# Graph attention in a four-part GNN kernel: one walk over the edges per layer in place of logits, softmax and sums one after the other

## The chip, the cores and the metric

The kernel runs on one core of one Trainium2 chip, as one program. The metric is the device time of one execution in microseconds (us). Every number below comes from the timed runs, from the profile of one execution, or is worked out from them. The engines are TensorE (PE, its weight loads PEld), VectorE (DVE), ScalarE (ACT), GpSimd (POOL) and SyncE (SP); the last three also issue DMAs.

## The reference

A graph has 3125 nodes with 32 features and 100,000 edges sorted by destination. Four parts follow each other, each with a residual and a layer norm: a transformer attention, a relational layer, three smoothing steps, and a graph attention (GATv2) of three layers with 8 heads. The change is in the last part. One layer of it is

```
xl = (x @ Wl + bl).reshape(n, H, C)          # H = 8 heads, C = 32
xr = (x @ Wr + br).reshape(n, H, C)
e = leaky_relu(xl[src] + xr[dst], 0.2)
logits = einsum('ehc,hc->eh', e, att)
m = segment_max(logits, dst)                 # per node and head
p = exp(logits - m[dst])
denom = segment_sum(p, dst)
out = segment_sum(xl[src] * (p / denom[dst])[:, :, None], dst).mean(axis=1) + bias
```

over the edges and one loop edge per node, then a batch norm.

## The kernel before, in words

The edges, in order of destination, are cut into G = 220 groups of 512 (K = 4 chunks of 128 edges, one edge of each chunk per partition). A group belongs to one block of 128 nodes. Where a block ends inside 512 edges, these 512 are walked again for the next block, so the 220 groups read only EG = 196 different sets of gathered rows. Four groups make a turn of the loops (RING = 4), so there are 55 turns.

One attention layer (`attention`) runs stage after stage, with a barrier in between:

- `tables` multiplies the node features by Wl (a table row of 296 floats per node goes to DRAM: 256 products, 8 linear logit terms, the 32 features) and by Wr (kept on chip as `m.R`).
- `logits` walks the groups. POOL gathers the 512 source rows of a group with four indirect DMAs (`gather`, line 620) into a ring of four slots. SP loads the group's one-hot matrix (256 KB, line 924). PE multiplies it by the block's rows (line 859); for one of the four chunks (PE_ADDS = 1) PE also adds the gathered rows by an identity matmul (line 861). DVE adds the other three chunks (line 736), takes max and weight (739, 745), copies the linear term (742), sums over 32 channels (721) and joins the two terms (710). SP stores the logits, and the 32 source features of each edge (line 942), to DRAM.
- `softmax_parts` loads all logits with consecutive edges along a partition, finds the maximum of each node with 32 scans of 880 steps (lines 1014, 1037: forward and back, with a carry between partitions through PE at 1061 to 1064), subtracts it, takes the exponential, and stores weights and maxima to DRAM.
- `weighted_sums` walks the groups again. SP loads features and one-hot matrix, DVE multiplies weights and features (line 1150), ACT copies three small columns (1169, 1173), PE sums per node with four matmuls of 273 columns (1196), DVE adds the result to the block's accumulator (`add_up`, line 671).
- `attention_out` and `batch_normalised` finish the layer.

The order of the work on each engine is written out in the code; engines meet only at semaphores. Each engine works its own instructions in order, so a waiting instruction holds all behind it on that engine. POOL counts a gathered group as landed (line 597) only when it comes past that wait, ahead of the next group's fourth gather.

## Time and profile before

| | us |
|---|---|
| median of 3 timed runs (9754.84 to 9772.41) | 9762.08 |
| span of the profiled execution | 9784.7 |
| the three attention layers from the first gathered row to the last sum | 4836.1 |
| one layer: logits | 1032.5 |
| one layer: softmax, with the loads behind it | 105.6 |
| one layer: weighted sums | 474.3 |
| the relational walk, in another part of the kernel | 1081.6 |

The profile has no time for the execution other than its span. A row of a table of windows reads: stretch, length, then busy time and number of instructions for PE, PEld, DVE, ACT and POOL, TensorE's granted clock as a share of its full speed, the busy share of the DMA engines, and GB/s. A row of grouped lines reads: line, engine, operation, destination <- source, shape, count, then total busy time and mean ns of one, then the idle time in front of them and what ended it. A row of the timeline reads: start, duration, engine, line, operation. Each fp32 matmul of the code is two instructions in the trace.

### The profile page before, as it was taken

How to read it: one execution, taken by the hardware profiler on the slowest of the kernel's cores; microseconds unless marked ns; L12 is line 12 of the kernel's file. 1: busy time of each engine (PE TensorE's matmuls, PEld its weight loads, DVE VectorE, ACT ScalarE, POOL GpSimd, SP SyncE). 2: the span in 40 equal slices, each digit the busy share in tenths (PEclk: the TensorE clock that was granted, in tenths of full speed). 3: DMA queues.
4: the chain of work that ended last, by engine and by line, in shares of the span. 5: the costliest groups of instructions: out<-in, count | busy, mean ns of one | idle time of the engine just before them, and what ended most of it. 6: DMA issues, size and time to landing. Idle time of an engine off the chain costs nothing. (4 is left out here: it accounts for less than half of the span.)

```text
span 9784.7 us, 183231 instructions
## 1 busy us (share of the span) xinstructions
PE 7267.9 (74%) x30867; PEld 5487.5 (56%) x30868; DVE 6309.0 (64%) x11370; ACT 907.5 (9%) x3742; POOL 4750.2 (49%) x5670
## 2 busy tenths in 40 slices
PE   1899969899997777756666639866663986666388
PEld 1899969788884334313444427644442774444266
DVE  1333356688865777701777867667786776778777
ACT  0222211100010000001000002200000220000012
POOL 0777610477644888800777710077771006777200
PEclk9999999899988999965888869788896987889698
DMA  9444445455531333384777756367775636777564
GB/s 43 112 120 121 118 138 188 118 156 153 152 107 59 108 108 108 114 318 176 185 189 191 195 135 171 104 180 188 192 197 138 168 113 169 189 190 197 140 167 122
DMA packets 1717751, 1476.66 MB, mean 151 GB/s; under 512 B 951333, under 2 KB 1311774, under 8 KB 1717140
## 3 DMA queue, kind: packets, MB, share of 16 engines
q1 hardware_dynamic: 1427508, 891.54, 35.0%
q0 software_dynamic: 163424, 409.43, 16.6%
q10 hardware_dynamic: 126720, 174.54, 4.9%
q8 instruction: 42, 0.69, 0.0%
q14 instruction: 57, 0.47, 0.0%
HBM read 1110.02 MB, written 364.81 MB: 151 GB/s over the span
## 5 line engine op out<-in xcount | busy, mean ns | idle before, releaser
L620 POOL DMA_INDIRECT gx<-table_g,gi x2352 | 2227.6, 947 | 799.2 <-issue 642.7
L859 PE MATMUL ps<-rows,oh 128*128 x5280 | 1728.4, 467 | 1070.5 <-POOLq L597 651.9
L859 PEld LDWEIGHTS ps<-rows,oh 128*128 128x128 f32 x5280 | 1113.2, 227 | 1657.1 <-POOLq L597 855.0
L1196 PE MATMUL ps<-work,oh 128*128 128x273 f32 (+1 forms) x7040 | 1662.8, 405 | 296.5 <-DVE work L1150 251.1
L1196 PEld LDWEIGHTS ps<-work,oh 128*128 128x128 f32 x7040 | 1360.4, 228 | 597.8 <-issue 220.7
L593 POOL COPY gi<-src_i 128x16 int32 (+1 forms) x250 | 51.2, 205 | 2322.5 <-ACTq L694 1669.5
L1150 DVE TENSOR_TENSOR work<-rows,xl 128x1024 f32<-128x1024 f32 (+1 forms) x880 | 872.7, 992 | 473.0 <-PE ps L1196 272.8
L736 DVE TENSOR_TENSOR work<-gx,ps 128x768 f32<-128x768 f32 x660 | 629.9, 954 | 688.5 <-PE ps L861 610.5
L1657 POOL TENSOR_SCALAR oh<-gx,lin 128x196 f32<-128x196 f32 x1176 | 906.2, 785 | 81.7 <-POOL lin L1653 81.2
L1382 PE MATMUL ps<-work,oh 128*128 128x272 f32 x3520 | 861.9, 398 | 45.5 <-issue 32.8
L620 POOL DMA_INDIRECT gx<-table_r,gi x784 | 742.5, 947 | 309.6 <-issue 195.6
L620 POOL DMA_INDIRECT gx<-table_t,gi x784 | 741.0, 945 | 268.7 <-issue 217.9
L1668 PE MATMUL ps<-oh 128*128 128x196 f32 x2352 | 680.2, 371 | 229.1 <-POOL oh L1657 202.8
L721 DVE TENSOR_REDUCE red<-work 128x32 f32<-128x1024 f32 x660 | 800.7, 1213 | 0.0
L1382 PEld LDWEIGHTS ps<-work,oh 128*128 128x128 f32 x3520 | 652.6, 190 | 180.2 <-issue 55.4
L1668 PEld LDWEIGHTS ps<-oh 128*128 128x128 f32 x2352 | 350.8, 188 | 657.9 <-DVE big L1628 482.2
L1628 DVE SCALAR_TENSOR_TENSOR big<-big,gx,ps 128x196 f32<-128x196 f32 x1176 | 492.2, 419 | 240.9 <-PE ps L1668 219.7
L745 DVE SCALAR_TENSOR_TENSOR work<-work,ps 128x768 f32<-128x768 f32 x660 | 625.6, 948 | 0.0
L671 DVE TENSOR_TENSOR big<-big,ps 128x273 f32 (+2 forms) x1100 | 486.4, 442 | 105.9 <-issue 72.0
L1324 DVE TENSOR_TENSOR work<-ps,gx 128x2048 f32<-128x2048 f32 x220 | 504.0, 2291 | 7.6
L859 PE MATMUL ps<-rows,ohT 128*128 x1760 | 419.1, 402 | 52.0 <-ACT ohT L804 30.5
L861 PE MATMUL ps<-gx,ident 128*128 x1320 | 447.6, 424 | 0.0
(291 smaller groups left out, 7800.1 us busy)
## 6 DMA issues: line engine op xcount, KB each, us to landing
oh<-hot_d SPq DMA_DIRECT2D x880, 256.0 KB, 2.7
oh<-hotT_d SPq DMA_DIRECT2D x660, 256.0 KB, 3.0
dense_d<-big SPq DMA_DIRECT2D x588, 98.0 KB
dense_d<-big ACTq DMA_DIRECT2D x588, 98.0 KB, 1.8
hotT_d<-ohT SPq DMA_DIRECT2D x220, 256.0 KB
hot_d<-oh ACTq DMA_DIRECT2D x220, 256.0 KB, 2.0
ohT<-hotT_d SPq DMA_DIRECT2D x220, 256.0 KB
xs_g<-gx SPq DMA_DIRECT2D x660, 64.0 KB
```

The source lines that it names most:

```text
L620: pool.indirect_dma_start(m.gx[:, u, k, 0:w], None, table, bass.IndirectOffsetOnAxis(m.gi[:, odd, u * K + k:u * K + k + 1].bitcast(U32), 0 ...
L721: nc.vector.tensor_reduce(m.red[:, half, :], prod(half).rearrange("p (k c) -> p k c", c=dh), AX.X, ALU.add).then_inc(s("reduced"), 1)
L736: nc.vector.tensor_tensor(tiles[:, 0:apart, :], rows[:, 0:apart, 0:cols], sums[:, 0:apart, :], ALU.add).then_inc(s("summed"), 1)
L745: nc.vector.scalar_tensor_tensor(out=tiles[:, 0:apart, :], in0=tiles[:, 0:apart, :], scalar=0.0, in1=att.to_broadcast([P, apart, cols]), o ...
L859: ins = nc.tensor.matmul(to, turned, rows, start=True, stop=not adds)
L1150: nc.vector.tensor_tensor(o, p, x, ALU.mult).then_inc(s("rhs"), 1)
L1196: ins = nc.tensor.matmul(sums(u), m.oh[:, u, k, :], rhs(u % 2)[:, k, :], start=(k == 0), stop=(k == K - 1))
L1324: nc.vector.tensor_tensor(rhs(half)[:, :, 0:NBASE * D].rearrange("p k (b c) -> p k b c", b=NBASE), scales[:, half, :, :].unsqueeze(3).to_b ...
L1382: ins = nc.tensor.matmul(m.psA[:, half, n * 512:n * 512 + ACC1 // 2], m.oh[:, slot, k, :], rhs(half)[:, k, n * ACC1 // 2:(n + 1) * ACC1 // 2],
L1628: nc.vector.scalar_tensor_tensor(out=sums[:, u, :], in0=sums[:, before(u), :], scalar=m.v_keep[:, bass.ds(v, 1)], in1=m.ps[:, u, 0:HIS], o ...
L1657: nc.gpsimd.tensor_scalar(his[:, u, :], m.hi_no[:, :], numbers[:, u:u + 1], None, ALU.is_equal).then_inc(s("high"), 1)
L1668: nc.tensor.matmul(m.ps[:, u, 0:HIS], spots[:, u, :], his[:, u, :], start=True, stop=True).then_inc(s("made"), 1)
```

## The change

`logits`, `softmax_parts` and `weighted_sums` of the three layers become one stage, `attention_walk`. (The transformer part keeps the old stages.) It has 55 turns of logits and, ten turns behind, 55 turns of sums, so 65 turns in all. The turns are cut into seven parts of eight turns (the last has seven), each with a softmax of its own. When a part's logits are stored, ACT loads them back (4 KB per partition), DVE runs the scans (128 steps each) at the start of the turn after, ACT takes the exponential and stores, and loads weights and maxima in edge order for the sums. A node whose edges lie in two parts has two maxima: at the start of a part's sums DVE sets the block's accumulator aside (`hold`), and one part later joins the two halves by the larger maximum (`join`). The gathered features stay on chip in a ring of eleven turns, copied by ACT, and are no longer stored to DRAM and read back. PE adds two of the four chunks (NEAR = 2) with one identity matmul of 512 columns. The linear term becomes a 33rd channel of the sum, so lines 742 and 710 go; to keep the scale, `att` is multiplied by 0.8 beforehand. The stage that marks where runs of equal destinations begin (`runs`) is run a second time, by parts. The row of ones that `tables` needs is set by POOL at the start of each `tables`, since its memory is shared now.

```diff
+TURNS = G // RING
+SPAN = 8
+PARTS = [(b, min(b + SPAN, TURNS)) for b in range(0, TURNS, SPAN)]
+LAG = SPAN + 2
+XTURNS = 11
+NEAR = 2
...
+def attention_walk(nc, m, name, layer):
...
+            def products(i, u):
...
+                dve.wait_ge(s("landed"), here[u] + 1)
+                dve.wait_ge(s("projected"), g + 1)
+                need(dve, s("logits"), g - 1)
+                nc.vector.tensor_tensor(tiles[:, 0:far], x[:, 0:far], z[:, 0:far], ALU.add).then_inc(s("summed"), 1)
+                nc.vector.scalar_tensor_tensor(out=tiles[:, far:K], in0=z[:, far:K], scalar=0.0,
...
+                nc.vector.scalar_tensor_tensor(out=tiles[:, 0:far], in0=tiles[:, 0:far], scalar=0.0,
...
+            def weigh(i, u, q, wrap):
...
+                dve.wait_ge(s("weights"), 32 * (q + 1))
+                dve.wait_ge(s("kept"), g + 1)
+                need(dve, s("added"), g - 1)
...
+                nc.vector.tensor_tensor(rhs(u % 2)[:, :, 0:cols].rearrange("p k (h c) -> p k h c", h=heads), p, x,
+                                        ALU.mult).then_inc(s("rhs"), 1)
+            def collect(i, u):
...
+                dve.wait_ge(s("added"), g + 1)
+                dve.wait_ge(s("acc"), g + 1)
...
+            def special(t, u):
+                if u:
+                    return
+                if t - 1 in closes:
+                    softmax(closes.index(t - 1))
+                if t - LAG in opens[1:]:
+                    q = opens.index(t - LAG)
+                    collect(t - LAG - 1, RING - 1)
+                    dve.wait_ge(s("acc"), RING * opens[q] + 1)
+                    if q > 1:
+                        join(q - 1)
+                    hold(q)
+            def body(i, u, lo, q):
+                si = i - LAG
+                if lo < TURNS:
+                    products(i, u)
+                if lo >= LAG:
+                    weigh(si, u, q, (lo - LAG) // XTURNS * XTURNS)
+                if lo < TURNS:
+                    if u:
+                        reduce(i, u - 1)
...
+                if lo >= LAG:
+                    if u:
+                        collect(si, u - 1)
...
+        @block.scalar
...
+            def keep(i, u, lo):
...
+                nc.scalar.copy(prod(u % 2)[:, :, :, D], rows[:, :, cols:cols + heads]).then_inc(s("lin"), 1)
...
+                nc.scalar.copy(kept_x(i - lo // XTURNS * XTURNS, u), rows[:, :, cols + heads:w]).then_inc(s("kept"), 1)
...
+        @block.tensor
...
+            def project(i, u):
...
+                need(pe, s("products"), g - 1)
...
+                for k in range(K):
+                    near = k >= far
+                    ins = nc.tensor.matmul(to[:, k * cols:(k + 1) * cols], m.oh[:, u, k, :], rows,
+                                           start=not near or k == far, stop=not near)
+                pe.wait_ge(s("landed"), eg + 1)
+                ins = nc.tensor.matmul(to[:, far * cols:K * cols].rearrange("p (k c) -> p k c", k=NEAR), m.ident[:, :],
+                                       rows_at(m, eg)[:, far:K, 0:cols], start=False, stop=True)
...
+            def body(i, u, lo, q):
+                if lo < TURNS and not (lo == TURNS - 1 and u == RING - 1):
+                    if u < RING - 1:
+                        project(i, u + 1)
+                    else:
+                        project(i + 1, 0)
+                if lo >= LAG:
+                    add(i - LAG, u)
...
+    with nc.cleanup_on_exit():
+        runs(nc, m, "parts", PARTS, False)
     for l in range(3):
...
-            logits(nc, m, name, H3, W3, l)
-            softmax_parts(nc, m, name, H3)
-            weighted_sums(nc, m, name, H3, ACC3)
+            attention_walk(nc, m, name, l)
```

VectorE before, one group in the loop of the logits (736 adds, 739 and 745 max and weight, 742 linear term, 721 sum over channels, 710 join of both):

```order
L736 TENSOR_TENSOR work<-gx,ps 128x768
L739 SCALAR_TENSOR_TENSOR work<-ps,att 128x256
L742 ISA
L742 COPY lin<-gx 128x32
L745 SCALAR_TENSOR_TENSOR work<-work,ps 128x768
L721 TENSOR_REDUCE red<-work 128x32
L710 SCALAR_TENSOR_TENSOR lg<-red,lin 128x32
```

and one group in the loop of the sums, some time later (658 reads the block's number, 671 adds to the accumulator):

```order
L1150 TENSOR_TENSOR work<-rows,xl 128x4x256
L658 ISA
L658 TENSOR_LOAD blk_i
L658 ISA x2
L671 ISA
L671 TENSOR_TENSOR big<-big,ps 128x273
```

VectorE now, one group in the loop of the walk (1354, 1355, 1359 are `products`, 1371 `weigh`, 1336 `reduce`, 703 and 1380 `collect`):

```order
L1354 TENSOR_TENSOR work<-gx,ps 128x16x32
L1355 SCALAR_TENSOR_TENSOR work<-ps,att 128x16x32
L1359 SCALAR_TENSOR_TENSOR work<-work,ps 128x16x32
L1371 TENSOR_TENSOR work<-spare,big 128x4x256
L1336 TENSOR_REDUCE lg<-work 128x32
L703 TENSOR_LOAD blk_i
L703 ISA x2
L1380 ISA
L1380 TENSOR_TENSOR big<-big,ps 128x273
```

The sums of the group ten turns back stand between the products of this group and the channel sum of the group before it.

TensorE now, one group in the same loop (1573 and 1574 read the block's and the gathered slot's number, 1581 and 1584 are `project`, 1599 is `add`):

```order
L1573 TENSOR_LOAD blk_i
L1573 ISA x2
L1574 TENSOR_LOAD eg_i
L1574 ISA x2
L1581 ISA
L1581 MATMUL ps<-rows,oh 128x256 x4
L1583 REGISTER_ALU
L1584 REGISTER_ALU
L1584 ISA
L1584 MATMUL ps<-gx,ident 128x512
L1599 MATMUL ps<-work,ohT 128x273 x4
```

The projection of the next group and the sums of an old one take turns on TensorE, in this order.

## Rows read from the trace of the kernel before

**Rows 1.** Windows: the three attention layers, first gathered row to last sum, added up

```profile
sum 4836.10, PE 3321.99 PEld 2383.76 DVE 3637.47 ACT 311.47 POOL 2275.58; mean PE 1107.33 PEld 794.59 DVE 1212.49 ACT 103.82 POOL 758.53
```

**Rows 2.** Windows: logits, softmax, sums of the first layer; the relational walk

```profile
4638.80:5671.30 1032.50, 681.74 (x2200) 470.27 (x2200) 783.86 (x1321) 0.00 (x0) 752.82 (x834) 0.86 0.73 189
5671.30:5776.90 105.60, 1.71 (x6) 0.54 (x6) 82.47 (x59) 7.96 (x5) 0.02 (x1) 0.50 0.25 103
5776.90:6251.20 474.30, 426.39 (x1760) 327.20 (x1760) 345.89 (x439) 95.80 (x660) 5.76 (x1) 0.94 0.67 167
1796.10:2877.70 1081.60, 1034.10 (x5280) 881.71 (x5280) 910.51 (x1540) 91.61 (x441) 750.92 (x832) 0.99 0.53 150
```

**Rows 3.** Grouped lines, logits of the first layer

```profile
L620 POOL DMA_INDIRECT gx<-table_g,gi x784 | 742.6, 947 | 267.8 <-issue 215.1 <-DMA gx<-table_g,gi 25.3 <-SPq L909 15.8
...
L721 DVE TENSOR_REDUCE red<-work 128x32 f32<-128x1024 f32 x220 | 266.9, 1213 | 0.0
L736 DVE TENSOR_TENSOR work<-gx,ps 128x768 f32<-128x768 f32 x220 | 210.0, 954 | 230.8 <-PE ps L861 204.0 <-DVE lg L710 26.3 <-POOLq L597 0.6
L745 DVE SCALAR_TENSOR_TENSOR work<-work,ps 128x768 f32<-128x768 f32 x220 | 208.5, 948 | 0.0
L739 DVE SCALAR_TENSOR_TENSOR work<-ps,att 128x256 f32<-128x256 f32 x220 | 91.9, 418 | 0.0
L742 DVE COPY lin<-gx 128x32 f32 x220 | 44.0, 200 | 0.0
L710 DVE SCALAR_TENSOR_TENSOR lg<-red,lin 128x32 f32<-128x32 f32 x220 | 42.6, 194 | 17.8 <-DVE red L721 0.2
```

**Rows 4.** Timeline of POOL, one gather in the logits

```profile
5210.39 0.95 POOL L620 DMA_INDIRECT gx<-table_g,gi  x1 [0.30 <-issue]
```

**Rows 5.** Timeline of VectorE, two groups of the logits without a wait

```profile
5393.98 0.95 DVE L736 TENSOR_TENSOR work<-gx,ps 128x768 f32<-128x768 f32 x1 [0.29 <-DVE lg L710]
...
5397.86 0.95 DVE L736 TENSOR_TENSOR work<-gx,ps 128x768 f32<-128x768 f32 x1 [0.29 <-DVE lg L710]
```

**Rows 6.** Grouped lines, sums of the first layer

```profile
L1196 PE MATMUL ps<-work,oh 128*128 128x273 f32 x1760 | 426.4, 404 | 86.7 <-DVE work L1150 86.7
...
L1150 DVE TENSOR_TENSOR work<-rows,xl 128x1024 f32<-128x1024 f32 x220 | 269.4, 1225 | 133.9 <-PE ps L1196 78.5 <-DMA xl<-xs_g 55.4
L671 DVE TENSOR_TENSOR big<-big,ps 128x273 f32 x219 | 94.7, 432 | 0.3 <-PE ps L1196 0.3
```

**Rows 7.** Timeline of TensorE, sums of the first layer

```profile
5998.81 9.36 PE L1196 MATMUL ps<-work,oh 128*128 128x273 f32 x39
```

**Rows 8.** Timeline of VectorE, the carry inside the softmax

```profile
5699.71 0.17 DVE L1018 COPY c<-big 128x8 f32<-128x8 f32 x1
5699.79 1.06 DVE L1019 TENSOR_REDUCE c<-new_seg 128x1 f32<-128x880 f32 x1
...
5702.31 0.41 DVE L1025 TENSOR_TENSOR_SCAN r<-r 8x128 f32<-8x128 f32 x1
...
5703.60 2.05 DVE L1037 TENSOR_TENSOR_SCAN big<-new_seg,c,big 128x880 f32<-128x880 f32 x1
```

**Rows 9.** Grouped lines of VectorE, the first 40 groups of the logits (4638.8 to 4853.7)

```profile
L736 DVE TENSOR_TENSOR work<-gx,ps 128x768 f32<-128x768 f32 x40 | 38.2, 955 | 69.7 <-PE ps L861 69.1 <-DVE lg L710 0.6
```

**Rows 10.** DMA issues: softmax results loaded in edge order (KB, us to landing)

```profile
big<-max_g SPq DMA_DIRECT2D x3, 832.0 KB, 14.1
```

**Rows 11.** Timeline, the stage that marks the runs, and the start of the next

```profile
161.52 1.30 SPq L451 DMA_DIRECT2D big<-key_d  x3
...
173.53 15.65 SPq L457 DMA_DIRECT2D last_t<-last_d  x1
...
208.82 1.41 PEld L497 LDWEIGHTS ps<-ident,X 128*32 128x32 f32 x8 [164.55 <-issue]
```

**Rows 12.** Grouped lines, the relational walk

```profile
L620 POOL DMA_INDIRECT gx<-table_r,gi x783 | 741.5, 947 | 308.8 <-issue 195.6 <-DVE work L1324 80.0 <-DMA gx<-table_r,gi 33.2
...
L1299 DVE TENSOR_TENSOR work<-gx,last_t 128x128 f32 x208 | 61.1, 294 | 0.0
```

More of the change, by code:

```diff
@@ L128, in allocate @@
     m.Z = sb("Z", [P, NB, D])
-    m.XT = sb("XT", [D + 1, NP])
+    m.zeros = m.Z[:, :, :].rearrange("p b d -> p (b d)")[:, 0:ACC3]
     rows = sb("rows", [P, max(NB * ROW3, G * K * H3)])
@@ L139, in allocate @@
     m.maxima = m.big[:, NB * ACC3:NB * ACC3 + G * K * H3]
+    at = NB * ACC3
+    m.x_kept = m.big[:, at:at + XTURNS * RING * K * D].rearrange("p (n k d) -> p n k d", k=K, d=D)
+    at += XTURNS * RING * K * D
+    m.held = m.big[:, at:at + ACC3]
+    at += ACC3
+    m.join = m.big[:, at:at + 8 * H3].rearrange("p (n h) -> p n h", h=H3)
+    at += 8 * H3
+    m.F_part = m.big[:, at:at + SPAN * RING * K * H3]
     at = DENSE_AT + 4 * VISITS
@@ L157, in allocate @@
     m.lg = sb("lg", [P, RING, K * H3])
-    m.xl = sb("xl", [P, RING, K, D])
     m.a1 = sb("a1", [P, 2, 4, K])
@@ L441, in _, with runs, per_run @@
             sp.wait_ge(s("src"), 16)
-    prev, own, nxt_k, f1, f2 = (b[:, n * RUN:(n + 1) * RUN] for n in range(5))
+    runs(nc, m, "all", [(0, TURNS)], True)
+def runs(nc, m, tag, spans, first_time):
+    prev, own, nxt_k, f1, f2 = (m.big[:, n * RUN:(n + 1) * RUN] for n in range(5))
+    def per_run(t):
+        return [(slice(16 * b, 16 * e), t[b * RING * GE:e * RING * GE].rearrange("(p f) -> p f", p=P))
+                for b, e in spans]
+    n_out = 2 if first_time else 1
     with ExitStack() as ctx:
-        s = Stage(nc, "runs")
+        s = Stage(nc, f"runs_{tag}")
         block = ctx.enter_context(nc.Block())
@@ L450, in _ @@
             for n, t in enumerate((prev, own, nxt_k)):
-                sp.dma_start(t, m.key_d[n:n + SL].rearrange("(p f) -> p f", p=P)).then_inc(s("keys"), 16)
+                for cols, keys in per_run(m.key_d[n:n + SL]):
+                    sp.dma_start(t[:, cols], keys).then_inc(s("keys"), 16)
             sp.wait_ge(s("flags"), 1)
-            for t, d in ((f1, m.first_d), (f2, m.last_d)):
-                sp.dma_start(d.rearrange("(p f) -> p f", p=P), t).then_inc(s("out"), 16)
-            sp.wait_ge(s("out"), 32)
-            for t, d in ((m.first_t, m.first_d), (m.last_t, m.last_d)):
+            for t, d in ((f1, m.first_d), (f2, m.last_d))[:n_out]:
+                for cols, flags in per_run(d):
+                    sp.dma_start(flags, t[:, cols]).then_inc(s("out"), 16)
+            sp.wait_ge(s("out"), 16 * n_out * len(spans))
+            for t, d in ((m.first_t, m.first_d), (m.last_t, m.last_d))[:n_out]:
                 sp.dma_start(t[:, :, :], d.rearrange("(g p k) -> p g k", p=P, k=K)).then_inc(s("in"), 16)
-            sp.wait_ge(s("in"), 32)
+            sp.wait_ge(s("in"), 16 * n_out)
         @block.vector
         def _(dve):
-            dve.wait_ge(s("keys"), 48)
-            nc.vector.tensor_tensor(f1, own, prev, ALU.not_equal)
+            dve.wait_ge(s("keys"), 48 * len(spans))
+            nc.vector.tensor_tensor(f1, own, prev, ALU.not_equal).then_inc(s("begins"), 1)
+            dve.wait_ge(s("begins"), 1)
+            for b, _ in spans:
+                nc.vector.memset(f1[0:1, 16 * b:16 * b + 1], 1.0).then_inc(s("begins"), 1)
+            dve.wait_ge(s("begins"), 1 + len(spans))
             nc.vector.tensor_tensor(f2, own, nxt_k, ALU.not_equal).then_inc(s("flags"), 1)
+            nc.vector.tensor_scalar(m.new_seg[:, :], f1, -BIG, None, ALU.mult)
             dve.wait_ge(s("flags"), 1)
-            nc.vector.tensor_scalar(m.new_seg[:, :], f1, -BIG, None, ALU.mult)
             nc.vector.tensor_scalar(m.end_seg[:, :], f2, -BIG, None, ALU.mult)
@@ L499, in _ @@
             turn(0)
+            pe.wait_ge(s("ones_row"), 1)
             for b in range(NB):
@@ L507, in _ @@
                                      stop=True).then_inc(s(f"made_{read}"), 1)
+        @block.gpsimd
+        def _(pool):
+            nc.gpsimd.memset(m.XT[D:D + 1, :], 1.0).then_inc(s("ones_row"), 1)
         @block.scalar
@@ L1834, in self_logits @@
     dve.wait_ge(s("self_logits"), len(steps))
-    nc.vector.tensor_tensor(m.self3[:, :, :], m.self3[:, :, :], m.R[:, :, W3:ROW3], ALU.subtract)
+    nc.vector.scalar_tensor_tensor(out=m.self3[:, :, :], in0=m.self3[:, :, :], scalar=1.0 / (1.0 - LEAK),
+                                   in1=m.R[:, :, W3:ROW3], op0=ALU.mult, op1=ALU.subtract)
 def attention_out(nc, m, l):
```

327 lines of the change are left out of this document (324 added, 3 removed).

## The prediction

> **What bounds the kernel now.** I read the windows first, since a busy share over the whole span mixes stages. The three attention layers take 4836.1 us of the span of 9784.7, 1612 each [rows 1]. In them no engine is full: VectorE is busy 1212 of 1612 us, TensorE 1107, POOL 759. By stage the reader sees why [rows 2]: in the logits POOL is busy 753 of 1032.5 us, in the softmax VectorE has 82 of 105.6 us and the other engines have next to nothing, in the sums TensorE has 426 of 474.3. Then I read each stage's grouped lines for what one group of 512 edges costs, and the timelines for the pace of an engine that does not wait.
>
> The logits go at POOL's pace. A gather takes 0.95 us and 0.30 more before the next [rows 4]; 784 of them are 980 us of 1032.5, and most of the idle time in front of them is "issue", not a wait for another engine [rows 3]. VectorE waits 204 us for line 861, that is, for the gathered rows [rows 3]; when it does not, a group takes it 3.88 us (5393.98 to 5397.86) [rows 5], against 4.69 on average (1032.5/220). The sums go at TensorE's pace: 39 matmul instructions in 9.36 us are 0.240 us each, eight of them 1.92 us a group [rows 7], and the stage takes 474.3/220 = 2.16.
>
> **What the change makes of a layer.** The gathers, the 220 groups, the projections and the sums stay; the three waits for a whole stage go, and the work of both loops lies side by side. So I ask for each engine what a group costs when logits and sums run together.
>
> VectorE. Its 256 and 768 column instructions take 418 and about 950 ns [rows 3], 1.04 ns a column; the three parts of `products` are 512 columns each, so 0.684 us each and 2.05 together. `reduce` has a 33rd channel: 1.213 + 32 x 0.00104 = 1.25 us. `weigh` is line 1150 (1.225), `collect` line 671 (0.432) [rows 6]. The copy at 742 and the join at 710 (0.200 + 0.194) go [rows 3]. Sum: 4.96 us a group. In the loop of before the durations add to 0.954 + 0.418 + 0.200 + 0.948 + 1.213 + 0.194 = 3.93 and the pace without a wait is 3.88, so durations end to end are a fair price for VectorE.
>
> TensorE. A matmul instruction of 256 columns is 0.240 x 256/273 = 0.225 us. `project` has eight, plus one pair of 512 columns (four more): 2.70. `add` has eight at 0.240: 1.92. Sum 4.62 us at the granted clock of the sums, 0.94 [rows 2].
>
> POOL. 1032.5/196 = 5.27 us for a set of gathered rows, as before; 220 groups read 196 sets, so 4.69 a group on average, but early groups share hardly any: the first 40 take 4853.7 - 4638.8 = 214.9 us, 5.37 each [rows 2, 9], and the 180 later ones (1032.5 - 214.9)/180 = 4.54.
>
> In the 45 turns that have both logits and sums VectorE is therefore the longest at 4.96, with TensorE close at 4.62. What comes on top I take from the two stages that one engine paces: the sums take 474.3 for 426.4 of TensorE, the relational walk 1081.6 for 1034.1 [rows 2], 0.22 us a group in both. A further 0.1 is for the reading of four slot numbers per turn, which had the 1.21 us of line 721 to hide behind and now has the 0.43 of `collect`. I take 5.3 us; the floor is 4.96. The ceiling is worked out below, at the slow case. DMA does not come into it: its share was 0.73 in 4.69 us and 0.67 in 2.16 [rows 2], together 4.87 us of work a group, of which the stored and reloaded features go; below 5.3 even with them.
>
> A layer, in order:
> - Turns 0 to 9, logits alone: 214.9 us, POOL's pace. The first softmax falls into turn 9 and stops VectorE for 21.8 (next item). POOL goes on meanwhile, up to four sets ahead; VectorE then needs 2.05 + 1.25 = 3.3 us for a group instead of 5.3, so four groups give back 8. Cost 14, together 229.
> - A softmax of a part, on VectorE: 32 scans of 128 steps at 0.41 (the one scan of 128 steps in the trace), 13.1. The carry, twice: 5703.60 - 5699.71 = 3.89, less 0.78 for a minimum over 128 values instead of 880, 3.1 each [rows 8]. Two instructions of 1024 columns, 1.2 each. Sum 21.8 us. (Scans at 880 steps are 2.05, so 0.30 for 128 by proportion: 18.2 is the lower end.) TensorE has nothing to do meanwhile and its clock is at half after such a pause (0.50 in the softmax of before [rows 2]); one group at half clock is 4.6 us more, of which some is hidden: 3. So 24.8, and there are five in the steady part: 124.
> - 180 groups at 5.3: 954.
> - Five boundaries of parts: VectorE waits for the last sums (1 us), sets the block aside (two instructions like line 671, 1 us), and in four of them joins: 17 small steps at 0.27 us (172 ns plus the step to the next, [rows 8]) and a turn through ACT, 5.5 us. Together 32.
> - Turns 55 to 64, sums alone: 40 x 2.16 = 86, the last softmax 22 with nothing beside it, a last boundary and the last join 14. Together 122.
> Sum 229 + 124 + 954 + 32 + 122 = 1461 us against 1612: 151 less per layer, 453 for three.
>
> The loads of weights and maxima I cost at nothing: 832 KB took 14.1 us to land [rows 10], a part has 512 KB, and from the end of the softmax to the first use there are four groups, 21 us. If they are late by 10 us each time, that is 7 x 10 x 3 = 210 us. The one-hot loads on SP stand behind a wait for the channel sum, but are issued a full group ahead.
>
> Added outside: the second `runs`. The first takes 208.8 - 161.5 = 47 us [rows 11]; the new one loads 21 pieces (0.43 us of issue each, 9.0 instead of 1.3) and writes and reloads one flag instead of two (the second reload held SP 15.65), so 47 + 8 - 15 = 40. The row of ones in `tables`: POOL needs 5.76 us for 6825 columns [rows 2], so 2.7 for 3200, partly beside the first transposes; between 0 and 2.7 five times, I take 6 in all.
>
> Net 453 - 46 = 407 us less: 9784.7 - 407 = 9378 in the profiled execution. The median of the runs lies 22.6 us below that execution, so **9355**.
>
> **The rivals.**
> A, VectorE keeps its 4.96 without any gap: 180 x 0.34 = 61 us a layer, 184 in all: 9171. For it: in the logits the pace without a wait was below the sum of durations. Against: TensorE at 4.62 leaves little room.
>
> B, the gather and `weigh` get in each other's way. `weigh` is the only large VectorE instruction of the walk with both inputs in SBUF, and in before it never ran beside gathers. If each `weigh` holds POOL for its 1.225 us, a set needs 5.27 + 1.225 x 180/156 = 6.68 us (156 sets remain after the first 40), 1043 us instead of 954: 89 x 3 = 266 more, 9621. Against it: in the relational walk line 1299 has two SBUF inputs too, 208 of them at 294 ns beside gathers that stay at 947 ns, the figure of the logits [rows 3, 12]; but it is short. The Trainium skill, "SBUF — State Buffer", section "SBUF: two separate sides", says that VectorE and GpSimd share a port pair that one holds for a whole instruction, and that two SBUF inputs on VectorE count only against a GpSimd operation that reads SBUF. The trace of line 1299 shows no such hold on the gathers.
>
> C, slower. The walk ties VectorE and TensorE together with two buffers each way: projection to products, products to the next projection, weigh to add, add to collect. If TensorE's clock falls, it becomes the longest, and since the pauses of VectorE then make TensorE's own pauses, it stays low. Break-even: 1612 - 46/3 = 1597, less the 507 us outside the steady part, over 180 groups is 6.05 us. TensorE reaches that, with 0.22 on top, at 4.62 x 0.94 / 5.83 = 0.74 of its clock. At 0.70 the pace is 6.42, a layer 1663, the kernel 9762 + 3 x 51 + 46 = 9961. For it: in the logits, where TensorE had long pauses, the clock was 0.86 [rows 2]. Against: even 0.86 gives 5.27, and with a busy share of 90% (sums) and 96% (relational walk) it was 0.94 and 0.99.
>
> That the change only moves the wait, with POOL pacing all, would need sets of more than 5.3 x 180/156 = 6.1 us, which is rival B.
>
> **How the numbers follow.** Forecast 0.61, A 0.12, B 0.14, C 0.11, and 0.02 for landing between. The range 9160 to 9670 holds the forecast with late loads (9355 + 210), A and B; it leaves out C and the worse half of what surrounds B. A change of 0.2%, 20 us, is what the runs can tell apart here (they spread by 18). Faster 0.87, same 0.02, slower 0.11.
>
> **What would show it.** In a walk's windows VectorE is busy over 85% in turns 10 to 54 and POOL's idle time ends on VectorE's or ACT's release of a slot, no longer on issue. A turn is near 21 us there. A softmax takes VectorE 20 to 25 us and appears seven times. TensorE's clock is 0.9 or more. I am wrong if VectorE's idle time in these turns is over 1 us a group, ended by TensorE or by a landing; if gathers last longer than 0.95 us beside `weigh`; or if the wait for weights in front of `weigh` is over 10 us each time.

## The result: 9171 us, and the profile after

The changed kernel takes 9170.78 us (median of 4 runs, 9152.16 to 9177.58), the kernel before beside it 9761.59. The ratio is 0.9388, with a 95% interval of 0.9371 to 0.9404: 591 us less, where the forecast was 407 less. One of the four runs of e1 below (14783 us, granted clock 0.48 where its others have 0.89) fell into a slower state of the chip and is left out of its median. The profiled execution has a span of 9163.4 us against 9784.7, so 621 less, and the windows say where. The three walks, first gathered row to last sum (columns: us, busy time of each engine):

```profile
sum 4183.00, PE 3293.05 PEld 2350.47 DVE 3446.10 ACT 635.03 POOL 2576.30; mean PE 1097.68 PEld 783.49 DVE 1148.70 ACT 211.68 POOL 858.76
```

That is 653.1 us less than [rows 1], 217.7 a layer. Outside the walks 32 us are added: the second marking of runs puts 39 between the end of the smoothing and the first gather (102.4 us, 63.4 before), and its first 21 loads hold SP's queue for 9.8 us, about as long as was forecast (9.0). Against the 39 stand 17 from a stage that the change doesn't touch, the filling of the dense layers' tables, which took 1077 us here and 1094 in the profile of before, and between 1074 and 1094 in those of the experiments; some 10 more are added in small amounts elsewhere, 3 of them between the layers.

```profile
4566.71 9.83 SPq L486 DMA_DIRECT2D big<-key_d  x21
```

VectorE and TensorE have about the busy time that they had, and POOL has 100 us a layer more, for the same 784 gathers. The walk of the first layer in its three parts, turns 0 to 9, 10 to 54 and 55 to 64 (columns: us, then PE, weight loads, DVE, ACT, POOL, the granted clock, DMA share, GB/s):

```profile
4667.40:4896.90 229.50, 150.03 (x416) 87.79 (x416) 144.76 (x214) 21.14 (x82) 162.28 (x180) 0.84 0.63 172
4896.90:5922.00 1025.10, 858.07 (x3255) 634.18 (x3256) 914.83 (x1401) 172.36 (x912) 693.26 (x655) 0.92 0.72 200
5922.00:6062.70 140.70, 90.12 (x332) 62.67 (x331) 89.21 (x163) 18.07 (x120) 0.00 (x0) 0.89 0.35 90
```

In the middle part VectorE is busy for 89% of the time. Its timeline there, one group and the start of the next, where nothing makes it wait:

```profile
5300.16 0.68 DVE L1354 TENSOR_TENSOR work<-gx,ps 128x512 f32<-128x512 f32 x1
5300.75 0.69 DVE L1355 SCALAR_TENSOR_TENSOR work<-ps,att 128x512 f32<-128x512 f32 x1
5301.35 0.68 DVE L1359 SCALAR_TENSOR_TENSOR work<-work,ps 128x512 f32<-128x512 f32 x1
5301.95 1.22 DVE L1371 TENSOR_TENSOR work<-spare,big 128x1024 f32 x1
5303.08 1.25 DVE L1336 TENSOR_REDUCE lg<-work 128x32 f32<-128x1056 f32 x1
5304.25 0.43 DVE L1380 TENSOR_TENSOR big<-big,ps 128x273 f32 x1
5304.63 0.69 DVE L1354 TENSOR_TENSOR work<-gx,ps 128x512 f32<-128x512 f32 x1
```

The durations are those of the forecast, 4.95 us together. But the next group starts after 4.47: each instruction begins before the recorded end of the one in front of it, 0.083 us for five of the six steps (the median over the walks, with next to no spread) and 0.05 for the step to the next group. A turn of four such groups lasts 18.0 to 18.2 us, from the start of its first add (line 1354) to that of the next turn; I call it quiet. Of the 34 plain turns of the middle part (no softmax, no border of parts in them) 20 last 17.9 to 19.0 us; the others last 19.7 to 23, most of them in the first half, and the mean is 19.3.

POOL's rows show what may make them longer; e5 below tests it. First all gathers of the middle part, then three in a row at the time of the group above (its weighting runs from 5301.95 to 5303.17):

```profile
L665 POOL DMA_INDIRECT gx<-table_g,gi x617 | 682.1, 1105 | 321.5 <-issue 167.1 <-ACT big L1513 73.8 <-DVE work L1355 47.6
```
```profile
5301.20 0.95 POOL L665 DMA_INDIRECT gx<-table_g,gi  x1 [0.30 <-issue]
5302.46 1.53 POOL L665 DMA_INDIRECT gx<-table_g,gi  x1 [0.30 <-issue]
5304.29 0.95 POOL L665 DMA_INDIRECT gx<-table_g,gi  x1 [0.30 <-issue]
```

The first gather began before the weighting and is not touched. The second began inside it and ends at 5303.99, 0.82 us after the weighting's end. So it is throughout: of the 2352 gathers of the walks those that meet no weighting take 956 ns on average; one that starts in a weighting with more than about 0.13 us to run ends 0.82 us after it, whenever it began, up to 2.0 us long; one that began before the weighting, or in its first 0.04 us (eight did), takes its 0.95. The weighting takes 1.22 either way. All gathers together last 2533 us against 2228 at [rows 3]'s 947 ns.

Where a part of the edges ends and the next begins, VectorE's row has gaps. Here the border in turn 34: the last collect in its usual place, the old part's last collect, the first step of the join, the last of the hold, the next group:

```profile
5453.83 0.43 DVE L1380 TENSOR_TENSOR big<-big,ps 128x273 f32 x1
5457.67 0.44 DVE L1380 TENSOR_TENSOR big<-big,ps 128x273 f32 x1 [3.42 <-PE ps L1599]
5458.92 0.15 DVE L1390 TENSOR_SCALAR big<-big 128x1 f32 x1 [0.81 <-DVE big L1380]
...
5464.51 0.30 DVE L1409 COPY big<-Z 128x273 f32 x1
5466.73 0.69 DVE L1354 TENSOR_TENSOR work<-gx,ps 128x512 f32<-128x512 f32 x1 [1.91 <-issue]
```

### The profile page after: what moved, and what is told of

The parts are those of the page before. It is cut to its first block and busy times, and to the rows that moved or that the text cites. A ratio compares the mean times of both kernels' runs of the same rounds, so it can differ in the third digit from the quotient of the medians.

```text
span 9163.4 us, 175178 instructions
## 1 busy us (share of the span) xinstructions
PE 7233.7 (79%) x30975; PEld 5480.4 (60%) x30976; DVE 6143.6 (67%) x11256; ACT 1230.9 (13%) x5089; POOL 5051.3 (55%) x5672
## 3 DMA queue, kind: packets, MB, share of 16 engines
q1 hardware_dynamic: 928212, 753.13, 28.8%
q0 software_dynamic: 163424, 409.43, 18.3%
## 5 line engine op out<-in xcount | busy, mean ns | idle before, releaser
L665 POOL DMA_INDIRECT gx<-table_g,gi x2352 | 2533.0, 1077 | 1145.8 <-issue 638.8
L1599 PE MATMUL ps<-work,ohT 128*128 128x273 f32 x5280 | 1417.4, 414 | 288.2 <-DVE work L1371 138.5
L1599 PEld LDWEIGHTS ps<-work,ohT 128*128 128x128 f32 x5280 | 1040.2, 200 | 796.1 <-issue 508.4
L1581 PE MATMUL ps<-rows,oh 128*128 x5280 | 1366.5, 405 | 156.9 <-issue 84.0
L1336 DVE TENSOR_REDUCE lg<-work 128x32 f32<-128x1056 f32 x660 | 821.8, 1245 | 0.0
L1371 DVE TENSOR_TENSOR work<-spare,big 128x1024 f32<-128x1024 f32 (+1 forms) x660 | 804.9, 1220 | 7.0 <-issue 6.8
L1354 DVE TENSOR_TENSOR work<-gx,ps 128x512 f32<-128x512 f32 x660 | 453.9, 688 | 465.9 <-PE ps L1584 409.0
L1852 PEld LDWEIGHTS ps<-work,oh 128*128 128x128 f32 x3520 | 652.7, 190 | 178.3 <-issue 52.1
L2105 DVE TENSOR_SCALAR oh<-iota_row,big 128x128 f32<-128x128 f32 x1176 | 486.6, 414 | 38.4 <-PE ps L2138 0.2
L1355 DVE SCALAR_TENSOR_TENSOR work<-ps,att 128x512 f32<-128x512 f32 x660 | 451.5, 684 | 0.0
```

The source lines that it names most:

```text
L665: pool.indirect_dma_start(m.gx[:, u, k, 0:w], None, table, bass.IndirectOffsetOnAxis(m.gi[:, odd, u * K + k:u * K + k + 1].bitcast(U32), 0 ...
L1336: nc.vector.tensor_reduce(m.lg[:, u, :], prod(u % 2).rearrange("p k h c -> p (k h) c"), AX.X, ALU.add).then_inc(s("logits"), 1)
L1371: nc.vector.tensor_tensor(rhs(u % 2)[:, :, 0:cols].rearrange("p k (h c) -> p k h c", h=heads), p, x, ALU.mult).then_inc(s("rhs"), 1)
L1581: ins = nc.tensor.matmul(to[:, k * cols:(k + 1) * cols], m.oh[:, u, k, :], rows, start=not near or k == far, stop=not near)
L1599: ins = nc.tensor.matmul(sums(half), m.ohT[:, half, k * P:(k + 1) * P], rhs(half)[:, k, :], start=(k == 0), stop=(k == K - 1))
L1852: ins = nc.tensor.matmul(m.psA[:, half, n * 512:n * 512 + ACC1 // 2], m.oh[:, slot, k, :], rhs(half)[:, k, n * ACC1 // 2:(n + 1) * ACC1 // 2],
```

## Experiments

All are edits of the changed kernel, except e4. Each was timed beside the kernel before, whose median lay between 9757 and 9768 us.

| run | us | ratio to before, 95% | against 9171 |
|---|---|---|---|
| the changed kernel | 9170.8 | 0.9388 (0.9371 to 0.9404) | |
| e1 each VectorE instruction waits | 10266.2 | 1.0503 (1.0478 to 1.0529) | +1095 |
| e9 four of six wait | 9585.1 | 0.9806 (0.9783 to 0.9828) | +414 |
| e2 TensorE adds one chunk | 9216.0 | 0.9436 (0.9420 to 0.9452) | +45 |
| e3 TensorE adds three | 9206.5 | 0.9429 (0.9412 to 0.9445) | +36 |
| e5 weights from PSUM | 9047.6 | 0.9272 (0.9255 to 0.9289) | -123 |
| e11 e5 with one chunk | 9145.6 | 0.9373 (0.9357 to 0.9389) | -25 |
| e6 tail with four buffers | 9114.2 | 0.9338 (0.9314 to 0.9362) | -57 |
| e7 join later | 9090.8 | 0.9320 (0.9298 to 0.9342) | -80 |
| e10 parts of five turns | 9239.4 | 0.9455 (0.9439 to 0.9471) | +69 |
| e8 e5, e6 and e7 | 8939.7 | 0.9159 (0.9141 to 0.9177) | -231 |
| e4 before, two chunks | 9803.6 | 1.0034 (1.0019 to 1.0049) | |

**Does VectorE set the pace, and do its instructions overlap?** e1 makes every VectorE instruction of turns 10 to 54 wait for the one before it; e9 leaves the collect and the next group's add free. (The lines between the waits, and the conditions that keep them to turns 10 to 54, are left out here.)

```diff
+    need(dve, s("acc"), g - RING * LAG)         # before the add; e1 only
     nc.vector.tensor_tensor(tiles[:, 0:far], ...).then_inc(s("summed"), 1)
+    dve.wait_ge(s("summed"), g + 1)             # before the near product
...
+    dve.wait_ge(s("read"), g + 1)               # before the far product
...
+    dve.wait_ge(s("products"), g + RING * LAG + 1)      # before weigh
...
+    dve.wait_ge(s("rhs"), (i - LAG) * RING + u + 1)     # before reduce
...
+    dve.wait_ge(s("logits"), i * RING + u)      # before collect; e1 only
```

> In turns 10 to 54 each VectorE instruction waits for the one before it on the same engine to be done. Theory (VectorE paces the quiet turns, and there an instruction starts about 0.08 us before the recorded end of the one before, so six of them take 4.47 us of time for 4.95 us of durations): the overlap goes, a group takes 4.95 us or more, 5.0 to 5.5 with the semaphore's way, and the 180 groups of a layer cost 90 to 180 us more: 270 to 540 us in all, 9440 to 9710 us. Rival (the recorded ends are late and nothing overlaps, or TensorE or the gathers set the 4.47 us): the six instructions wait for what is done anyway, the quiet turns stay at 18.0 to 18.4 us and the time within 60 us of 9171.

> As e1_own_waits, but only in the chain add, near product, far product, weighting, reduce, whose sequencer work between two instructions is small; the collect and the next group's add stay free. Theory (VectorE's starts overlap the end of the one before): by the starts in e1 the four steps of the chain grow from 0.60, 0.60, 0.60 and 1.13 us to 0.72, 0.79, 0.82 and 1.26, 0.66 us a group, so a quiet turn lasts 20.2 to 20.8 us and the time is 9370 to 9500 us, since turns that gathers pace give part back. Rival (e1's cost was all the sequencer's, which could not read the next registers ahead of a wait): quiet turns of 18.1 to 18.7 us, 9160 to 9220.

Both got slower by far more than the rival allows, so the overlap is real and the waits are not for what is done anyway. That VectorE paces the quiet turns does not follow from these two alone, since waits as dear as these would make it the slowest engine in any case; e2 shows it. Both also went beyond the theory's number: a plain turn takes 28.8 us in e1 and 23.4 in e9 (medians). The rows of e9 show two costs, not one. The end of a turn in it:

```profile
5607.69 0.69 DVE L1354 TENSOR_TENSOR work<-gx,ps 128x512 f32<-128x512 f32 x1
5608.41 0.69 DVE L1357 SCALAR_TENSOR_TENSOR work<-ps,att 128x512 f32<-128x512 f32 x1
5609.21 0.69 DVE L1363 SCALAR_TENSOR_TENSOR work<-work,ps 128x512 f32<-128x512 f32 x1
5610.19 1.23 DVE L1377 TENSOR_TENSOR work<-spare,big 128x1024 f32 x1 [0.30 <-DVE work L1363]
5611.46 1.25 DVE L1336 TENSOR_REDUCE lg<-work 128x32 f32<-128x1056 f32 x1
5612.62 0.43 DVE L1386 TENSOR_TENSOR big<-big,ps 128x273 f32 x1
5614.99 0.69 DVE L1354 TENSOR_TENSOR work<-gx,ps 128x512 f32<-128x512 f32 x1 [1.93 <-issue]
```

Where a wait has nothing behind it but the next instruction (add to near product, weighting to reduce), the start moves from 0.083 before the end to 0.03 after it: 0.60 becomes 0.72, 1.14 becomes 1.26 (medians). That is the overlap by itself, 0.12 to 0.13 us an instruction. Where address registers are computed behind the wait, the step grows more (far product to weighting, 0.60 to 0.98), and at a turn's start, where the next four slot numbers are read, 1.93 us of "issue" appear here: a gap of over 1 us stands at all 102 starts of plain turns in e9 (median 1.8), and at 14 of 102 in the changed kernel. So there the sequencer reads these registers while VectorE works, and a wait on the engine's own last instruction stops it. In e1 the same happens at each collect, which looks up its block: its start moves from 0.083 us before the reduce's end to 0.94 after it (median).

```profile
L1388 DVE TENSOR_TENSOR big<-big,ps 128x273 f32 x114 | 50.2, 440 | 105.2 <-DVE lg L1336 71.6 <-issue 18.3 <-PE ps L1611 14.1
```

So the direction of the theory held; its size missed the sequencer.

**What the second chunk is worth.** e2 and e3 change one number; e3 also splits the identity matmul at the PSUM bank. e4 makes the same choice in the kernel before.

```diff
-NEAR = 2
+NEAR = 1        # e2; NEAR = 3 in e3;  e4: PE_ADDS = 2 in the old logits
```

> TensorE adds one of four chunks again, in the one walk. Theory (VectorE paces): two instructions of two chunks become instructions of three and one of one, a group costs VectorE about 0.27 us more, the quiet turns go from 18.1 to about 19.2 us, and the time rises by 180 x 0.27 x 3 = 146 us to about 9317. Rival (TensorE paces the walk): a group costs TensorE 0.45 us less, the time falls by up to 150 us. Rival (gathers pace most of it): within 30 us of 9171.

> TensorE adds three of four chunks (its identity matmul in two pieces). Theory: VectorE's group falls to about 4.2 us, but TensorE's, 4.6 to 4.8 us by its busy time now, grows by about 0.45 us and becomes the bound: quiet turns of 19.5 to 20.5 us, the time up by 150 to 300 us, 9320 to 9470. Rival (TensorE has more room than its busy time shows and VectorE still paces): quiet turns of 17 us, 9020 to 9050. Rival (gathers pace): within 30 us of 9171.

> One part of the change alone, in the kernel before: TensorE adds two of four chunks in the logits, with softmax and sums as they were. Theory (in the old logits the gathers pace, so VectorE's and TensorE's shares don't set the end): within 30 us of 9762. Rival (the second chunk is worth on its own what it takes off VectorE, 0.27 us in 220 groups of three layers): 9584 us.

VectorE's add, between 5000 and 5900 us of the changed kernel, of e2 and of e3:

```profile
L1354 DVE TENSOR_TENSOR work<-gx,ps 128x512 f32<-128x512 f32 x155 | 106.6, 688 | 62.1 <-PE ps L1584 39.6 <-issue 14.0 <-POOLq L642 5.3
```
```profile
L1354 DVE TENSOR_TENSOR work<-gx,ps 128x768 f32<-128x768 f32 x152 | 145.0, 954 | 40.1 <-PE ps L1584 25.7 <-issue 11.0 <-DVE lg L1336 1.6
```
```profile
L1354 DVE TENSOR_TENSOR work<-gx,ps 128x256 f32<-128x256 f32 x153 | 64.5, 421 | 108.4 <-PE ps L1585 94.1 <-issue 10.4 <-POOLq L642 2.2
```

Quiet turns took 19.15 us in e2 and 19.45 in e3, the first as the theory said, the second at its lower edge: with one chunk VectorE's own work grows by 0.26 a group, with three VectorE waits for TensorE in every group (the last row). TensorE's rows, in a quiet turn of the changed kernel and in one of e3:

```profile
5301.48 1.89 PE L1581 MATMUL ps<-rows,oh 128*128 x8
5303.20 1.02 PE L1584 MATMUL ps<-gx,ident 128*128 x2
5304.06 2.01 PE L1599 MATMUL ps<-work,ohT 128*128 128x273 f32 x8
5305.91 1.89 PE L1581 MATMUL ps<-rows,oh 128*128 x8
```
```profile
5605.75 2.01 PE L1600 MATMUL ps<-work,ohT 128*128 128x273 f32 x8
5607.60 1.89 PE L1581 MATMUL ps<-rows,oh 128*128 x8
5609.32 1.45 PE L1585 MATMUL ps<-gx,ident 128*128 x4
5610.61 2.01 PE L1600 MATMUL ps<-work,ohT 128*128 128x273 f32 x8
```

From start to start a group takes TensorE 4.86 us in e3 (5605.75 to 5610.61) and 4.43 in the changed kernel (5301.48 to 5305.91), just below VectorE's 4.47. TensorE has no idle time in either row, so a busy share can't tell which of the two engines paces the changed kernel's quiet turns. e2 can: there TensorE has less to do, and the turn grows by 1.05 us, all of VectorE's four times 0.26, so VectorE had no time to spare.

The whole time, though, rose by 45 and 36 us and not by 146 and more. The reader sees it in the first two rows of VectorE: it has 38 us more of work in the add and 22 less of waiting. Turns that were over 20 us anyway did not grow; the mean of the plain turns went from 19.3 or 19.4 to 19.8 only.

In the kernel before, two chunks are 0.3% slower, 44 us where the theory allowed 30: the logits go from about 1031 to 1040 us a layer. There the gathers pace, so VectorE's shorter work buys nothing; that TensorE's longer one is what costs the 9 us is likely and not tested. The part of the change with the adds is worth something only inside the walk.

**What the held gathers cost.** ScalarE copies the group's weights into a PSUM bank that lies idle, and VectorE reads them there, so that its weighting has one input in SBUF.

```diff
+    p_now = m.psC[:, 1, 0:K * heads].rearrange("p (k h) -> p k h", k=K)
 # ScalarE, before its three copies for the sums
+    need(act, s("rhs"), g)
+    nc.scalar.copy(p_now, weights(m.w_part, q, local)).then_inc(s("staged"), 1)
 # VectorE, weigh
-    dve.wait_ge(s("weights"), 32 * (q + 1))
-    p = weights(m.w_part, q, g - RING * opens[q]).unsqueeze(3).to_broadcast(shape)
+    dve.wait_ge(s("staged"), g + 1)
+    p = p_now.unsqueeze(3).to_broadcast(shape)
```

> ScalarE copies a group's 128x32 weights into a PSUM bank, and the weighting product reads them there, so that only one of its inputs lies in SBUF. Theory (a gather that runs beside the product with two SBUF inputs ends only 0.82 us after it; 306 us of GpSimd's time in all, which show where gathers pace: 34 plain turns of a layer last 19.3 us on average where a quiet one lasts 18.1): no gather lasts longer than 1.0 us, plain turns average 18.1 to 18.6 us, and the time falls by 3 x 34 x 0.7 to 1.2 = 71 to 122 us, to 9050 to 9100. Rival 1 (the gathers' length lies in GpSimd's slack, and turns of 20 to 23 us come from late slots or late data): gathers fall to 0.95 us and the time stays within 25 us of 9171. Rival 2 (the product is slower from PSUM, or waits for ScalarE's copy): quiet turns above 18.5 us, the time 9200 or more.

The theory held, with a gain 2 us beyond its range. The gathers of all three walks, and the weighting in the first (4888 to 5870 us):

```profile
L665 POOL DMA_INDIRECT gx<-table_g,gi x2352 | 2232.6, 949 | 1319.1 <-issue 642.5 <-ACT big L1514 322.3 <-DVE work L1356 217.7
```
```profile
L1372 DVE TENSOR_TENSOR work<-ps,big 128x1024 f32<-128x1024 f32 x179 | 217.7, 1216 | 1.0 <-ACT ps L1522 1.0
```

No gather that starts inside the weighting is held any more (473 do, none takes over 1.0 us); the weighting costs what it did and waits 1 us in all for the copy. The plain turns average 18.3 to 18.4 us instead of 19.3 to 19.5, and softmax turns are shorter by 1.2 us each. So 123 of the 306 us by which gathers were longer had shown in the time; the rest lay in POOL's slack.

e11 asks whether it was the gathers that absorbed VectorE's extra work in e2:

> The weights from PSUM as in e5, and TensorE adds one of four chunks as in e2. In e2 a quiet turn grew by 1.05 us and the time only by 45 us of the 146 that 180 groups of three layers would make. Theory (the rest was absorbed in turns that held-up gathers made long anyway; without the hold they are short, and VectorE's share counts in nearly all): against e5's 9048 us, 30 to 36 us a layer in the plain turns and up to 8 more behind softmaxes, so 9130 to 9175 us. Rival (what absorbed it was TensorE's smaller share, which helps here as it did there): again about 45 us, 9080 to 9105.

98 us more than e5, where e2 had 45 more than the changed kernel. It was the gathers; without the hold nearly all plain turns go at VectorE's pace (mean 19.0 to 19.2, quiet 19.0).

**The tail and the borders.** e6 gives the last ten turns the four table buffers that the projections no longer use, and four PSUM buffers. e7 leaves the old part's last collect in its usual place, behind the first group's reduce, and puts join and hold behind it (ScalarE's part of the join moves back by one group with them).

```diff
 # e6, SP, TensorE and VectorE, turns 55 to 64
+    def sums_tail(u):
+        return sums(u) if u < 2 else m.psA[:, u - 2, 0:acc_w]
...
-                    ins = nc.tensor.matmul(sums(half), m.ohT[:, half, k * P:(k + 1) * P], rhs(half)[:, k, :],
+                    ins = nc.tensor.matmul(sums_tail(u) if late else sums(half),
+                                           m.oh[:, u, k, :] if late else m.ohT[:, half, k * P:(k + 1) * P],
+                                           rhs(half)[:, k, :],
...
 # e7, VectorE, body; the same join and hold are taken out of special()
-                    elif lo > LAG and lo - LAG not in opens:
+                    elif lo > LAG:
                         collect(si - 1, RING - 1)
+                    if lo - LAG in opens[1:] and not u:
+                        dve.wait_ge(s("acc"), RING * opens[q] + 1)
+                        if q > 1:
+                            join(q - 1)
+                        hold(q)
```

> In the ten last turns of a walk, where only sums are left, four tables and four PSUM buffers in turn in place of two. Theory (a group there takes 2.63 us and not the 2.16 us of the old sums because the table for the sums is asked for only when the one before the last is used up): a group takes 2.0 to 2.2 us, 40 groups give back 17 to 25 us a layer, the time is 9095 to 9120. Rival (TensorE there waits for ScalarE's three copies and VectorE's product): 2.5 us or more, the time within 20 us of 9171.

> At the border of two parts the last collect of the old part, the join and the hold come after the first turn's products, weighting and reduce in place of before them. Theory (the border costs VectorE 12 us where the join's own instructions take 5.3 to 6: 3.4 us more go in a wait for TensorE's sums that were just asked for, 1.9 us in the way to the next product): a border costs 4 to 5.5 us less, six of them in three layers give 72 to 99 us, the time is 9070 to 9100. Rival (TensorE is behind after a softmax whatever the order, and the wait comes back at the next product): the time within 25 us of 9171.

e6: the row of TensorE's sums in the tail (5922 to 6062.7), and after the edit (5925 to 6058.7):

```profile
L1599 PE MATMUL ps<-work,ohT 128*128 128x273 f32 x326 | 89.0, 421 | 36.3 <-DMA ohT<-hot_d 12.3 <-DVE big L1380 10.8 <-DVE work L1371 8.3
```
```profile
L1606 PE MATMUL ps<-work,oh 128*128 128x273 f32 x320 | 83.0, 414 | 21.7 <-DVE work L1374 17.1 <-ACT work L1526 1.9 <-DVE big L1383 1.8
```

The wait for the table's landing is gone; what is late next is VectorE's weighting. A turn of sums went from 10.5 to 9.0 us in this layer and to 8.8 in the other two, 2.63 to 2.25 and 2.19 a group: the upper end of the theory's 2.0 to 2.2, and the time is in its range.

e7, the same steps of a border as above:

```profile
5439.64 0.43 DVE L1380 TENSOR_TENSOR big<-big,ps 128x273 f32 x1
5440.87 0.15 DVE L1390 TENSOR_SCALAR big<-big 128x1 f32 x1 [0.81 <-DVE big L1380]
...
5446.11 0.30 DVE L1409 COPY big<-Z 128x273 f32 x1
5446.82 0.69 DVE L1354 TENSOR_TENSOR work<-gx,ps 128x512 f32<-128x512 f32 x1 [0.41 <-DVE big L1409]
```

From the usual collect's end to the next add are 6.75 us, against 12.47 before (5454.26 to 5466.73, with the old part's last collect, 0.44, in it). TensorE's sums are there when VectorE comes for them, and the slot numbers were read earlier in the turn. The theory held.

**What a part costs.** More and shorter parts, seven turns of lag.

```diff
-SPAN = 8, LAG = SPAN + 2, XTURNS = 11
+SPAN = 5, LAG = SPAN + 2, XTURNS = 8
```

> Eleven parts of five turns, sums seven turns behind, in place of seven parts of eight, ten behind. Theory (by the turns of the changed kernel a softmax costs VectorE 21.6 us, some 18 with scans of 80 in place of 128, and a border 10 us, and neither is hidden; a turn less of lag saves 14 us, 20 of lead-in and 11 of tail less one plain turn): 4 x 28 - 3 x 13 = 70 us a layer, 9340 to 9430 us. Rival (gathers run ahead in a softmax and give back half of it in the turns behind it, as they gave back half of what the products cost in e2): 4 x 14 - 3 x 13 = 17 us a layer, 9190 to 9250.

The time fell to the rival's range, though each of the theory's terms is in the trace: a softmax turn is 17.7 us above a plain one, a border turn 9.7, and a turn of lag gave 14.7. What the theory left out is that plain turns got shorter, 18.8 for 19.3 or 19.4 us. Over 48 turns that is 26 us a layer, and the walk ends 23 longer instead of about 48. That with a pause of VectorE every five turns the gathers catch up oftener, as the rival has it, fits this but is not shown; e10 without the hold would test it.

**All three.**

> The three edits together (weights from PSUM, four buffers in the tail, the join later). If they act in different places (plain turns, tail, borders) their gains add up: with the middle of each theory, 95 + 63 + 85 us, about 8930 us; with the rivals only, about 9171. If TensorE becomes the bound of the quiet turns, or gathers stay it, less than the sum of the three single runs by 30 us or more.

```profile
sum 3956.90, PE 3237.89 PEld 2335.41 DVE 3435.89 ACT 714.23 POOL 2264.04; mean PE 1079.30 PEld 778.47 DVE 1145.30 ACT 238.08 POOL 754.68
```

8939.7 us, 231 less than the changed kernel and 8.4% less than the kernel before. The single gains add up to 260, 29 more, just short of the 30 that would have spoken for a common bound. In the walks alone they are 115, 47 and 78, together 240, of which e8 has 226: the three places touch little.

## Why the prediction was right, and where it was not

The forecast was 9355 us, range 9160 to 9670; measured 9171, in the range and near its lower end. Of the mechanism, three waits for whole stages fall away and the walk then goes at VectorE's pace, both halves are shown (windows; e2, e3, e11). That it fell into the range was partly luck. The sum was made for the profiled execution: 9378 forecast, 9163 measured, 215 less. The 22.6 us that I then took off to get to the median did not come again; the median of the changed kernel lies 7 above its profiled execution. Without those 22.6 the lower end of the range would have been 9183, above the measured time. And borders and tail cost 37 us a layer more than forecast, 111 in all; had they come as forecast, the time would have been some 9060. The terms of the sum, for the first layer:

| term | forecast | measured |
|---|---|---|
| turns 0 to 9 with the first softmax | 229 | 229.5 |
| 45 turns of work | 954 (21.2 a turn) | 868 (19.3) |
| five softmaxes | 124 (24.8) | 108 (21.6) |
| five borders | 32 | 50 |
| turns 55 to 64 | 122 | 141 |
| layer | 1461 | 1395 |
| outside the walks, in all | +46 | +32 |

**The step that failed** is VectorE's pace: "durations end to end are a fair price for VectorE", 4.96, with 0.22 and 0.1 on top, 5.3 us. A quiet group takes 4.47. The overlap is worth 0.49 of the 0.83; the other 0.34 were gaps that a quiet turn doesn't have, because the sequencer reads slot and block numbers while the engine works (e9 makes them appear). In the mean of the plain turns, 4.82 a group, 0.35 did come on top, as much as forecast, but from another cause: mostly held gathers, since without the hold the mean is 4.6 (e5). The row that should have warned me stood in the prediction: 3.88 us for 3.93 of durations [rows 5]. But that loop had a gap of 0.29 us of its own in it, at the same rows [rows 5]; it hid an overlap several times as large as the 0.05 that I read from it. The Trainium skill, "VectorE: DVE Perf Modes", section "The DRAIN you can't avoid", has it that the next instruction does not start until the pipe of the one before is empty, but that an instruction which is not "held" (one that need not wait for all earlier ones) starts earlier; the trace's starts, 0.083 us ahead of the recorded end, agree with the second half. It also says of a chain of copies that a semaphore after each costs nothing extra. Here a wait puts the start 0.03 us behind the end, 0.12 us dearer; the measurement decides.

**Rival B was real and I gave it 0.14.** Its mechanism, a gather held by the weighting, is in the rows of POOL, and e5 takes it away. Its price was wrong: 266 us more by "each holds POOL for its 1.225 us"; measured 123, as only gathers that start inside a weighting are held, and most of those in POOL's slack. My ground against it, line 1299 with 208 instructions at 294 ns beside gathers of 947 [rows 12], could not show it in a mean: if a gather ends 0.82 us after such an instruction, one that starts within its 0.29 us is at most 0.16 longer. The single gathers of the kernel before do show it. Twelve that start 0.08 to 0.12 us into line 1299 take 0.99 to 1.04 us, where gathers that start outside it take 0.946 on average, and all twelve end 0.81 to 0.84 us after it. One of them, with the instruction:

```profile
1893.55 0.29 DVE L1299 TENSOR_TENSOR work<-gx,last_t 128x128 f32 x1
1893.63 1.02 POOL L620 DMA_INDIRECT gx<-table_r,gi  x1 [0.30 <-issue]
```

So the prediction's sentence that this trace shows no such hold was wrong, and the size of the hold could have been read ahead of the change. "It is short" was the right doubt and should have counted for more. The rule that I cited, the Trainium skill's "SBUF — State Buffer", section "SBUF: two separate sides", agrees with the trace of the walk on the gather's side; that the VectorE instruction would be blocked by a gather that started first, which the same rule has, the trace does not show (393 weightings begin right behind the products while a gather runs; they take 1.22 to 1.24 us, and all but one start 0.08 before the end of the instruction ahead of them).

**Rival A's number**, 9171, is the measured time, but not its reason. A had VectorE at 4.96 without a gap; what was measured is 4.47 in quiet turns and 4.82 on average, held gathers included, with borders and tail dearer than in the sum. Errors of opposite sign met there.

**Rival C** did not come: the clock was 0.92 in the middle part, and TensorE, at 4.43 us a group in quiet turns, stays below VectorE only just, as e3 shows from the other side.

**The smaller terms.** A softmax took VectorE 20.2 to 20.9 us from its first instruction to its last, a little under the sum of the rows (21.8); the 21.6 of the table are what a turn with one lasts beyond a plain turn. Of the 3 us for a slow clock behind it about 1 shows: the second group behind a softmax takes 5.5 us on average and not 4.5. There TensorE's sums wait for ScalarE's copies, and its matmuls run slowly (eight sums in 3.24 us and not 2.01, at a granted clock of 0.67 from 5430 to 5439 us); which of the two makes the delay is not shown. A border costs 10 and not 6.4: the join's steps were priced high (5.5 us, 4.5 in the rows), but I took 1 us for the wait for the last sums, where TensorE had just begun them (3.42), and nothing for the registers behind it (1.91). e7 shows that this was the order and not the work. In the tail I carried over 2.16 us a group from the old sums [rows 6], with their four tables in turn; the walk has two there, and e6 gives most of the difference back. The weights' loads cost nothing, as forecast: no wait for them stands in front of a weighting.

Of what I said would show it: VectorE is busy for 89% of turns 10 to 54 (over 85 said), seven softmaxes (20 to 21 us, the last and shorter one 18.7, where 20 to 25 were said), a clock of 0.92. A turn was 19.3 us and not near 21. POOL's idle time is still "issue" for 167 of its 321 us, and only then a release; and gathers longer than 0.95 us were on the list of what would make me wrong, rightly.

## What to carry to other kernels

Price a busy engine by the distance between the starts of two groups that wait for nothing, and take out of that distance what the new loop will not have, before you call the sum of durations its pace; a gap and an overlap can cancel in one row. A VectorE instruction with two inputs in SBUF beside GpSimd's gathers is worth a copy of the smaller input into PSUM by an engine with time to spare. When loops are merged, look at each place where one engine asks for what another was only just told to make: borders and tails are cheap to reorder (137 us here for two edits).

## What the runs showed of the hardware

- VectorE's instructions start 0.083 us before the recorded end of the one before when neither waits, and 0.03 after it with a wait between them. A wait on the engine's own last result also stops its sequencer: 1.8 us per turn of register reads came into the open (median, e9), and about 0.9 per look-up of a block (e1).
- A gather that starts inside a VectorE instruction with two SBUF inputs ends 0.82 us after that instruction (820 to 822 ns on average for every offset from 0.2 to 1.1 us); one that started before is not held, and the VectorE instruction is not longer. With one input in PSUM no gather that starts inside it is held (2352 gathers at 949 ns on average, e5). With a short instruction of 0.29 us the hold is there too, 0.04 to 0.1 us for single gathers, and a mean over all gathers hides it (line 1299 in the kernel before).
